# Cross attention and feed-forward of a decoder layer: half of the rotary queries ahead of the scores, statistics a step sooner, one quantising pass on ScalarE

## The chip, the cores and the metric

The kernel runs on one core of a Trainium2 chip. The metric is the device time of one execution in microseconds, as the median of several runs. One execution was also recorded by the hardware profiler; its span, from the first to the last instruction, is a little shorter than its time.

## What is computed

One decoder layer on x of 32 x 64 rows of 256 numbers (2,048 rows), fp32: a self attention over the first axis, a cross attention over 64 context rows, and a feed-forward layer with ternary weights and quantised activations. Each is added to x. The change touches the last two.

```python
x = x + _L0_attn_ref(_layernorm(x, axis=-1), L0_attn_weight_qkv, L0_attn_weight_out)
x = x + _L0_xattn_ref(_layernorm(x, axis=-1), ctx_2048, itok_BxS_0_1023, ...)
x = x + _L0_ffn_ref(_layernorm(x, axis=-1), L0_ffn_weight, L0_ffn_bias)

def _L0_xattn_ref(q, kv, seg_id, W_kvc, W_dq, W_uq, W_qr, W_uk, W_kr, W_uv, W_o):
    kv_c = kv @ W_kvc
    q_c = q @ W_dq
    q_nope = (q_c @ W_uq).reshape(b, lq, H, HD).transpose(0, 2, 1, 3)
    q_rope = (q_c @ W_qr).reshape(b, lq, H, R).transpose(0, 2, 1, 3)
    ...
    q_rope = _rope(q_rope, lq)
    k_rope = _rope(k_rope, lk)
    scores = (jnp.einsum('bhqd,bkhd->bhqk', q_nope, k_nope) + jnp.einsum('bhqr,bkr->bhqk', q_rope, k_rope)) * scale
    ...
    attn = jax.nn.softmax(scores, axis=-1)
    out = jnp.einsum('bhqk,bkhd->bqhd', attn, v).reshape(b, lq, H * HD)
    return out @ W_o

def _L0_ffn_ref(x, weight, bias):
    rms = jnp.sqrt(jnp.mean(x * x, axis=-1, keepdims=True) + EPS)
    xn = x / rms
    ...
    x_scale = jnp.max(jnp.abs(xn), axis=-1, keepdims=True) / QB
    x_q = jnp.clip(jnp.round(xn / (x_scale + EPS)), -QB, QB)
    out = jnp.einsum('bsk,nk->bsn', x_q, w_ternary)
    out = out * gamma[:, 0] * x_scale
    return out + bias
```

## The kernel before

The 2,048 rows are 16 tiles of 128. Self attention is one sweep over the tiles (`step_a`), cross attention and feed-forward together a second (`step_b`). Between them x goes to DRAM and back, since the two attentions cut the rows differently. The instructions of each engine stand in the order in which the code writes them, and semaphores hold the engines together: `wait_ge` ahead of an instruction, `then_inc` behind it. An engine runs in order, so a wait holds everything that is queued behind it.

`sweep` calls `step_b(i, p)` on each engine for i from -2 to 19, with p the parity of i. Step i works on several tiles at once, and all buffers are double. On TensorE (line 882) a full step is:

- `scores_b(i)`: scores, transposed, into half of the PSUM tensor `quad`
- `queries(i + 1, 1 - p, 0, range(2))`: the rotary queries of the next tile, 8 head pairs in two groups of 4, one PSUM bank each
- `turn_scores(i)`: the scores, which ScalarE has copied to `st`, are turned into the other half of `quad`
- `turn_p(i - 1)`: the probabilities `pn` of the tile before are turned, and ScalarE copies them to `pt`
- `transpose_x(i + 2)`: the normalised tile `xh` is turned
- `queries(i + 1, ..., 1, (0,))`: latent queries into the bank that the rotary group left free; `weigh_b(i - 1)`, the context product, which waits until VectorE has masked the scores of tile i, as they share `quad`; `q_c(i + 2)`; the second latent group
- `project_b(i - 1)` in two halves, with the quantised tile's turn between them and `feed_forward(i - 2)` behind.

VectorE (line 1105) does in a step: `finish(i - 3)` and `residual_b(i - 2)`; the statistics of tile i - 2 for the feed-forward's norm and of tile i + 2 for the attention's norm (`bn_stats`, `bn_aggr`); `rope_queries(i + 1)` for both groups, each two passes over a bank, one by cosines into `qq`, one by sines into `q_sin`; `standardise` of tile i - 2 into `h3`, its `largest` magnitude, and `standardise` of tile i + 2 into `xh`; the mask and the row maximum of tile i; `quantise(i - 2)`; `add_rope(i + 1)`; the row sum and its reciprocal. The tile names `x2`, `x2b` and `h3` are views of one tensor, which the profile calls `late`.

GpSimd (line 436) takes the reciprocal roots (`inverse_root`, `inverse_rms`), the two adds `biased` and `add_feed_forward`, `submax` (`sd`, scores less their row maximum) and `normalise` (`pn`, P). ScalarE (line 594) copies from PSUM, takes the exponentials, and `squares` for the mean square of `h3`. SP (line 374) loads tiles, stores results, and swaps the halves of `q_sin` by four DMAs into `q_sw`, for which `add_rope` waits.

## Time and profile before

| | us |
|---|---|
| median of 3 runs | 418.14 (416.94 to 418.55) |
| the profiled execution | 417.53 |
| its span | 415.4 |
| TensorE busy, matmuls | 345.9 (83%) |
| VectorE busy | 302.7 (73%) |
| ScalarE busy | 168.1 (40%) |
| GpSimd busy | 160.5 (39%) |

In the profile PE is TensorE's matmuls and PEld its weight loads, DVE is VectorE, ACT ScalarE, POOL GpSimd, SP the engine that issues most DMAs. L12 is line 12 of the kernel. A busy share is an average over the whole span; the sweep of cross attention begins near 150 us, its steps 2 to 14 fill 193 to 382 us, and there the shares are higher. The mean granted TensorE clock is 0.951 of full speed over the span. Matmul ends are modelled: the last of a group is shown to last some 0.15 us beyond the start of what follows.

### The profile page before, as it was taken

The page shows a single profiled execution, that of the slowest core. Times are in us where ns is not written, and L with a number is a line of the kernel's source. Part 1 is how long each engine was busy: PE and PEld are TensorE (multiplying, and loading weights), DVE is VectorE, ACT ScalarE, POOL GpSimd, SP SyncE. Part 2 cuts the span into 40 slices and gives each one's busy share as a digit, 9 for nine tenths or more (in the row PEclk, how much of TensorE's full clock was granted, in tenths as well). Part 3 has the DMA queues.
Part 4 walks back from the last instruction along what each step waited for, and adds up shares of the span by engine and source line. Part 5 has one row for each costly group of instructions (what it writes and reads, how often), then busy time and mean ns, then how long its engine had stood idle before and what let it go on. Part 6 is the DMA issues. An engine that isn't in the chain of part 4 may idle for free. (4 is left out here: it accounts for less than half of the span.)

```text
span 415.4 us, 10569 instructions
## 1 busy us (share of the span) xinstructions
PE 345.9 (83%) x4140; PEld 260.6 (63%) x4140; DVE 302.7 (73%) x603; ACT 168.1 (40%) x350; POOL 160.5 (39%) x214
## 2 busy tenths in 40 slices
PE   0959888988879958779999999999999999998760
PEld 0848766777658436567666676766667666674440
DVE  1257676767552555795988998898898889889853
ACT  1243434343423442434543553454356345435421
POOL 1142434343434010235363554536355453635223
PEclk9997999999985986989999999999999999999996
DMA  6670433111110122312220331132033113202000
GB/s 172 203 303 5 119 114 102 32 53 33 36 29 14 47 56 65 89 33 58 65 67 11 77 78 36 42 77 67 13 77 77 32 45 78 63 2 64 14 13 25
DMA packets 18657, 26.84 MB, mean 65 GB/s; under 512 B 5233, under 2 KB 14257, under 8 KB 18481
## 3 DMA queue, kind: packets, MB, share of 16 engines
q1 hardware_dynamic: 18176, 25.32, 22.1%
q10 hardware_dynamic: 432, 0.85, 0.8%
q8 instruction: 33, 0.54, 0.5%
q14 instruction: 16, 0.12, 0.1%
HBM read 12.53 MB, written 4.19 MB: 40 GB/s over the span
## 5 line engine op out<-in xcount | busy, mean ns | idle before, releaser
L281 POOL TENSOR_TENSOR pn<-pe,ri 128x512 f32<-128x512 f32 (+1 forms) x31 | 45.3, 1462 | 80.2 <-DVE ri L990 80.2
L273 POOL TENSOR_TENSOR sd<-sm,mx 128x512 f32<-128x512 f32 (+1 forms) x31 | 46.2, 1491 | 62.9 <-DVE mx L982 62.8
L862 PE MATMUL bank<-wvo,ctxo 128*128 128x256 f32 x256 | 62.4, 387 | 2.7 <-ACT ctxo L573 2.7
L862 PEld LDWEIGHTS bank<-wvo,ctxo 128*128 128x128 f32 x256 | 46.1, 190 | 10.4 <-ACT ctxo L573 4.7
L643 PE MATMUL bank<-xt,wqkv 128*128 128x128 f32 x256 | 39.4, 301 | 1.6 <-issue 1.1
L801 PEld LDWEIGHTS bank<-qct,wq_rope 96*128 96x128 f32 x256 | 31.5, 200 | 12.6 <-issue 11.8
L478 ACT ACTIVATE pe<-sd 128x512 f32<-128x512 f32 (+1 forms) x32 | 26.9, 840 | 28.9 <-POOL sd L273 28.7
L635 PE MATMUL bank<-ident,xh 128*128 128x128 f32 x64 | 14.2, 307 | 28.4 <-DVE xh L969 27.0
L557 ACT ACTIVATE st<-quad 128x1024 f32<-128x1024 f32 x16 | 16.4, 1023 | 52.0 <-PE quad L820 52.0
L643 PEld LDWEIGHTS bank<-xt,wqkv 128*128 128x128 f32 x256 | 33.7, 204 | 4.9 <-issue 1.4
L801 PE MATMUL bank<-qct,wq_latent 96*128 96x128 f32 x256 | 36.0, 286 | 0.0
L801 PE MATMUL bank<-qct,wq_rope 96*128 96x128 f32 x256 | 34.5, 290 | 0.4 <-ACT qct L568 0.4
L801 PEld LDWEIGHTS bank<-qct,wq_latent 96*128 96x128 f32 x256 | 33.3, 203 | 0.8 <-issue 0.8
L987 DVE TENSOR_REDUCE rs<-pe 128x16 f32<-128x512 f32 (+1 forms) x32 | 30.3, 946 | 3.9 <-ACT pe L478 3.9
L1061 DVE TENSOR_TENSOR qq<-bank,cos_t 128x512 f32<-128x512 f32 x32 | 22.0, 686 | 14.6 <-PE bank L801 14.6
L820 PE MATMUL quad<-qq,kall 64*64 64x512 f32 x256 | 31.2, 602 | 1.2 <-DVE qq L1067 1.0
L982 DVE TENSOR_REDUCE mx<-sm 128x16 f32<-128x512 f32 (+1 forms) x32 | 30.5, 953 | 1.1
L400 POOL TENSOR_TENSOR ve<-mv,ln_eps 128x1 f32<-128x1 f32 x48 | 9.2, 192 | 57.0 <-DVE mv L964 57.0
L635 PEld LDWEIGHTS bank<-ident,xh 128*128 128x128 f32 x64 | 7.9, 149 | 33.4 <-DVE xh L969 17.3
L969 DVE TENSOR_SCALAR xh<-xall,mv,rstd 128x256 f32<-128x256 f32 x32 | 13.1, 408 | 20.9 <-POOL rstd L402 20.9
L402 POOL TENSOR_TENSOR rstd<-ve,neg_half 128x1 f32<-128x1 f32 x48 | 26.4, 551 | 3.8
L434 POOL TENSOR_TENSOR rq<-vq,neg_half 128x1 f32<-128x1 f32 x16 | 8.8, 550 | 45.0 <-ACT vq L587 45.0
(113 smaller groups left out, 669.0 us busy)
## 6 DMA issues: line engine op xcount, KB each, us to landing
q_sw<-q_sin SPq DMA_DIRECT2D x64, 128.0 KB, 2.3
xall<-x SPq DMA_DIRECT2D x16, 128.0 KB
qq<-w_o SPq DMA_DIRECT2D x1, 2048.0 KB, 12.4
x_dram<-x SPq DMA_DIRECT2D x16, 128.0 KB
xall<-x_dram SPq DMA_DIRECT2D x16, 128.0 KB, 2.2
out<-res SPq DMA_DIRECT2D x16, 128.0 KB, 1.7
kall<-kall SPq DMA_DIRECT2D x8, 128.0 KB, 2.5
wqkv<-w_qkv_t ACTq DMA_DIRECT2D x2, 384.0 KB, 6.7
```

Of the source, the lines that this page charges most:

```text
L273: eng.tensor_tensor(sd[:, p, 0:m].rearrange("p (h k) -> p h k", h=H), sm[:, p, 0:m].rearrange("p (h k) -> p h k", h=H), mx[:, p, :, None]. ...
L281: eng.tensor_tensor(pn[:, p, 0:m].rearrange("p (h k) -> p h k", h=H), pe[:, p, 0:m].rearrange("p (h k) -> p h k", h=H), ri[:, p, :, None]. ...
L402: eng.tensor_tensor(rt[:, p, :], vet[:, p, :], neg_half[:, :], ALU.pow).then_inc(done, 1)
L478: eng.activation(pe[:, p, 0:H * width], sd[:, p, 0:H * width], ACT.Exp, scale=scale).then_inc(done, 1)
L635: last = eng.transpose(dst[:, k, :], xh[:, p, k * P:(k + 1) * P], ident[:, :])
L643: last = eng.matmul(dst[:, f, :], wqkv[:, k, (f0 + f) * P:(f0 + f + 1) * P], xt[:, p, k, :], start=k == 0, stop=k == KT - 1)
L801: last = eng.matmul(bank[g][:, h * P:(h + 1) * P], w[:, 4 * g + h, :], qct[:, p, :], start=True, stop=True)
L820: last = eng.matmul(quad[64 * b:64 * b + 64, s, :].rearrange("p (h q) -> p h q", h=HP), kall[rows[s], s ^ part, t, 64 * b:64 * b + 64], qq ...
L862: last = eng.matmul(b_y, ctxo[:, p, h, :], wvo[:, h, :], start=h == 0, stop=h == HP - 1)
L982: eng.tensor_reduce(mx[:, p, :], sm[:, p, 0:H * width].rearrange("p (h k) -> p h k", h=H), AX.X, ALU.max).then_inc(done, 1)
L987: eng.tensor_reduce(rs[:, p, :], pe[:, p, 0:H * width].rearrange("p (h k) -> p h k", h=H), AX.X, ALU.add).then_inc(summed, 1)
L1061: last = eng.tensor_tensor(dst.rearrange("p h (b q) -> p (h b) q", b=BPT), src, table[:, None, :].to_broadcast([P, HP, N]), ALU.mult)
```

## The change

Four things are edited, all in the second sweep.

- **TensorE** computes the first group of the next tile's rotary queries ahead of the scores, and the second behind them. In step 0 both still stand ahead.
- **VectorE** takes the statistics of the attention's norm one step sooner (tile i + 3 in step i, behind the row maximum), and GpSimd their reciprocal root behind `submax`. SP loads tile i + 3 in step i. Step -2 does tile 0 as well. The two pairs of rotary passes are parted: `finish`, both `standardise` (now `xh` first) and `largest` stand between them; `finish` stands behind the residual and the first pair.
- **Quantising**: the product of `h3` and the reciprocal root mean square, once VectorE's, is a pass of ScalarE (`scaled`), for which VectorE's first scaling pass waits. VectorE clips from above in that pass, clips from below and rounds in the next, and removes the rounding constant in the last.
- **Smaller moves**: GpSimd's two adds stand ahead of `inverse_rms`. ScalarE's `squares` stands ahead of `p_t` in all steps, where it stood behind in steps 16 and 17.

```diff
@@ SP
             def step_b(i, p):
-                if live(i + 2):
-                    load_b(i + 2, p)
+                if i == -2:
+                    load_b(0, p)
+                if live(i + 3):
+                    load_b(i + 3, 1 - p)
@@ GpSimd
             def step_b(i, p):
+                if i == -2:
+                    inverse_root(0, p, b_mean, mv, ve, b_var, rstd, b_rstd)
                 if live(i - 2):
                     inverse_root(i - 2, p, c_mean, mv3, ve3, c_var, rstd3, c_rstd)
-                if live(i + 2):
-                    inverse_root(i + 2, p, b_mean, mv, ve, b_var, rstd, b_rstd)
-                if live(i - 2):
-                    inverse_rms(i - 2, p)
                     biased(i - 2, p)
                 if live(i - 3):
                     add_feed_forward(i - 3, 1 - p)
+                if live(i - 2):
+                    inverse_rms(i - 2, p)
                 if live(i) and not softmax_on_vector(i):
                     submax(eng, i, p, N, b_max, b_exp, b_diff)
+                if live(i + 3):
+                    inverse_root(i + 3, 1 - p, b_mean, mv, ve, b_var, rstd, b_rstd)
@@ ScalarE
+            def scaled(t, p):
+                eng.wait_ge(c_rq, t + 1)
+                need(eng, c_xq, t - 1)
+                eng.activation(hc[:, p, :], h3[:, p, :], ACT.Copy, scale=rq[:, p, :]).then_inc(c_scaled, 1)
+
             def step_b(i, p):
-                first = i == 0
-                last = i >= NT
-                if live(i) and not first:
+                if live(i):
                     scores_t(i, p)
-                if live(i - 2) and not last:
+                if live(i - 2):
                     squares(i - 2, p)
-                if first:
-                    scores_t(i, p)
                 if live(i - 1):
                     p_t(i - 1, 1 - p, 0)
                     p_t(i - 1, 1 - p, 1)
-                if last and live(i - 2):
-                    squares(i - 2, p)
                 if live(i + 2):
                     x_t(i + 2, p, b_xt_ps, b_qc_ps, b_xt, b_t)
+                if live(i - 2):
+                    scaled(i - 2, p)
@@ TensorE
                 first = i == 0
+                if live(i + 1):
+                    queries(i + 1, 1 - p, 0, (0,))
                 if live(i) and not first:
                     scores_b(i, p)
                 if live(i + 1):
-                    queries(i + 1, 1 - p, 0, range(2))
+                    queries(i + 1, 1 - p, 0, (1,))
@@ VectorE, quantise
-                eng.tensor_scalar(hc[:, p, :], h3[:, p, :], rq[:, p, :], None, ALU.mult).then_inc(c_scale, 1)
+                eng.wait_ge(c_scaled, t + 1)
+
+                eng.tensor_scalar(hr[:, p, :], hc[:, p, :], xsr[:, p, :], QB, ALU.mult, ALU.min).then_inc(c_scale, 1)
                 eng.wait_ge(c_scale, steps + 4)
-                eng.tensor_scalar(hr[:, p, :], hc[:, p, :], xsr[:, p, :], ROUND, ALU.mult, ALU.add).then_inc(c_scale, 1)
-                eng.wait_ge(c_scale, steps + 5)
-                eng.tensor_scalar(hc[:, p, :], hr[:, p, :], ROUND + QB, ROUND - QB, ALU.min, ALU.max).then_inc(c_scale, 1)
-                eng.wait_ge(c_scale, steps + 6)
+                eng.tensor_scalar(hc[:, p, :], hr[:, p, :], -QB, ROUND, ALU.max, ALU.add).then_inc(c_rounded, 1)
+                eng.wait_ge(c_rounded, t + 1)
                 need(eng, c_t_ps, t - 1)
                 eng.tensor_scalar(xq[:, p, :], hc[:, p, :], -ROUND, None, ALU.add).then_inc(c_xq, 1)
@@ VectorE
-                last = i == NT + 1
-                if live(i - 3) and not last:
-                    finish(i - 3, 1 - p)
+                if i == -2:
+                    statistics(0, p, xall[:, 0, :], x1_in[p], nth(0, p), stat, mv, b_stat, b_mean, b_xh)
                 if live(i - 2):
                     residual_b(i - 2, p)
                     statistics(i - 2, p, x2[:, p, :], c_x2, i - 1, stat3, mv3, c_stat, c_mean, c_h)
-                if last:
+                if live(i + 1):
+                    rope_queries(i + 1, 1 - p, 0)
+                if live(i - 3):
                     finish(i - 3, 1 - p)
                 if live(i + 2):
-                    statistics(i + 2, p, xall[:, i + 2, :], x1_in[p], nth(i + 2, p), stat, mv, b_stat, b_mean, b_xh)
-                if live(i + 1):
-                    rope_queries(i + 1, 1 - p, 0)
-                    rope_queries(i + 1, 1 - p, 1)
+                    standardise(i + 2, p, xall[:, i + 2, :], mv, rstd, xh, b_rstd, b_xt_ps, i + 1, b_xh)
                 if live(i - 2):
                     standardise(i - 2, p, x2[:, p, :], mv3, rstd3, h3, c_rstd, c_ssq, i - 3, c_h)
                     largest(i - 2, p)
-                if live(i + 2):
-                    standardise(i + 2, p, xall[:, i + 2, :], mv, rstd, xh, b_rstd, b_xt_ps, i + 1, b_xh)
+                if live(i + 1):
+                    rope_queries(i + 1, 1 - p, 1)
                 if live(i):
                     mask_b(i, p)
                     row_max(i, p, N, b_masked, b_max)
                     if softmax_on_vector(i):
                         submax(eng, i, p, N, b_max, b_exp, b_diff)
+                if live(i + 3):
+                    statistics(i + 3, 1 - p, xall[:, i + 3, :], x1_in[1 - p], nth(i + 3, 1 - p), stat, mv, b_stat, b_mean, b_xh)
```

The order of the built programs, at three places. First TensorE at the start of a full step of the second sweep (wq_rope: rotary queries; `quad<-qq`: scores; `quad<-ident,st`: their turn). Before, and then after (its lines count from the changed file):

```order
L820 MATMUL quad<-qq,kall 64x512 x8
L801 MATMUL bank0<-qct,wq_rope 128x128 x4
L801 MATMUL bank1<-qct,wq_rope 128x128 x4
L830 MATMUL quad<-ident,st 128x128 x8
L838 MATMUL quad<-ident,pn 128x128 x8
L635 MATMUL bank2<-ident,xh 128x128 x2
```

```order
L807 MATMUL bank0<-qct,wq_rope 128x128 x4
L826 MATMUL quad<-qq,kall 64x512 x8
L807 MATMUL bank1<-qct,wq_rope 128x128 x4
L836 MATMUL quad<-ident,st 128x128 x8
L844 MATMUL quad<-ident,pn 128x128 x8
L641 MATMUL bank2<-ident,xh 128x128 x2
```

One rotary group has moved from between the scores and their turn to ahead of the scores. Next VectorE, from the statistics of a full step to its row maximum (bank0 and bank1: the two rotary groups; `late`: the feed-forward's tile). Before, and then after:

```order
L961 BN_STATS stat<-xall 128x6
L964 BN_AGGR mv<-stat 128x2
L1061 TENSOR_TENSOR qq<-bank0,cos_t 128x512
L1061 TENSOR_TENSOR q_sin<-bank0,sin_q 128x512
L1061 TENSOR_TENSOR qq<-bank1,cos_t 128x512
L1061 TENSOR_TENSOR q_sin<-bank1,sin_q 128x512
L969 TENSOR_SCALAR late<-late,mv3,rstd3 128x256
L1076 TENSOR_REDUCE mh<-late 128x1
L969 TENSOR_SCALAR xh<-xall,mv,rstd 128x256
L1051 TENSOR_TENSOR sm<-quad,window 128x1024
L982 TENSOR_REDUCE mx<-sm 128x16
```

```order
L1069 TENSOR_TENSOR qq<-bank0,cos_t 128x512
L1069 TENSOR_TENSOR q_sin<-bank0,sin_q 128x512
L1111 SCALAR_TENSOR_TENSOR ffs<-bank3,xs,gamma_b 128x256
L977 TENSOR_SCALAR xh<-xall,mv,rstd 128x256
L977 TENSOR_SCALAR late<-late,mv3,rstd3 128x256
L1084 TENSOR_REDUCE mh<-late 128x1
L1069 TENSOR_TENSOR qq<-bank1,cos_t 128x512
L1069 TENSOR_TENSOR q_sin<-bank1,sin_q 128x512
L1059 TENSOR_TENSOR sm<-quad,window 128x1024
L990 TENSOR_REDUCE mx<-sm 128x16
L969 BN_STATS stat<-xall 128x6
L972 BN_AGGR mv<-stat 128x2
```

`xh` stands behind two rotary passes and `ffs`, and ahead of the late tile; the statistics of `xall` have moved behind the row maximum. Last ScalarE in step 16, where the last tile's P is copied (`pt`) and its contexts follow (`ctxo`). Before, and then after:

```order
L563 ACTIVATE pt<-quad 128x512 x2
L584 ACTIVATE hsq,ssq<-late 128x256
L587 ACTIVATE vq<-ssq 128x1
L573 ACTIVATE ctxo<-quad 128x2x8x64
L592 ACTIVATE xqt<-bank3 128x256
```

```order
L589 ACTIVATE hsq,ssq<-late 128x256
L592 ACTIVATE vq<-ssq 128x1
L568 ACTIVATE pt<-quad 128x512 x2
L597 ACTIVATE hc<-late,rq 128x256
L578 ACTIVATE ctxo<-quad 128x2x8x64
L602 ACTIVATE xqt<-bank3 128x256
```

The squares stand ahead of the copies of P, and the new pass between these and the contexts.

## Rows read from the trace of the kernel before

**Rows 1.** Busy time by stretch: us; busy us of PE, PEld, DVE, ACT, POOL; clock.
```profile
294.98:309.54 14.56, 13.53 (x99) 9.99 (x99) 13.20 (x26) 6.70 (x13) 7.15 (x9) 1.00 0.22 56
...
367.79:382.03 14.24, 12.94 (x94) 9.38 (x93) 12.39 (x23) 6.26 (x11) 6.43 (x7) 1.00 0.19 47
```

**Rows 2.** Waits, 197 to 384: who waits, for whom; total, times, longest.
```profile
PE bank L635 <- DVE xh L969: 12.4, 12, 1.0
```

**Rows 3.** Timeline of TensorE, one step: start, us, engine, line, op, out<-in, xcount [idle].
```profile
296.85 2.05 PE L801 MATMUL bank<-qct,wq_rope 96*128 96x128 f32 x16
298.74 1.04 PE L830 MATMUL quad<-ident,st 128*128 128x128 f32 x8
299.62 1.04 PE L838 MATMUL quad<-ident,pn 128*128 128x128 f32 x8
301.68 0.44 PE L635 MATMUL bank<-ident,xh 128*128 128x128 f32 x2 [1.03 <-DVE xh L969]
303.01 1.09 PE L852 MATMUL quad<-pt,kvn 64*64 64x512 f32 x8
```

**Rows 4.** Timeline of VectorE, the same step.
```profile
296.61 0.40 DVE L961 BATCH_NORM_STATS2 stat<-xall 128x6 f32<-128x256 f32 x1
...
298.05 0.69 DVE L1061 TENSOR_TENSOR qq<-bank,cos_t 128x512 f32<-128x512 f32 x1 [0.72 <-PE bank L801]
298.66 0.68 DVE L1061 TENSOR_TENSOR q_sin<-bank,sin_q 128x512 f32<-128x512 f32 x1
...
301.22 0.40 DVE L969 TENSOR_SCALAR xh<-xall,mv,rstd 128x256 f32<-128x256 f32 x1
301.54 1.22 DVE L1051 TENSOR_TENSOR sm<-quad,window 128x1024 f32<-128x1024 f32 x1
302.80 1.22 DVE L982 TENSOR_REDUCE mx<-sm 128x16 f32<-128x1024 f32 x1
...
304.56 1.59 DVE L1089 TENSOR_SCALAR hc<-late,rq 128x256 f32<-128x256 f32 x1
306.18 0.35 DVE L1091 TENSOR_SCALAR hr<-hc,xsr 128x256 f32<-128x256 f32 x1
```

**Rows 5.** Timeline of GpSimd, the same step.
```profile
297.38 0.55 POOL L402 TENSOR_TENSOR rstd<-ve,neg_half 128x1 f32<-128x1 f32 x1
...
302.29 0.73 POOL L422 TENSOR_TENSOR late<-late,bias_b 128x256 f32<-128x256 f32 x1
...
304.10 1.90 POOL L273 TENSOR_TENSOR sd<-sm,mx 128x1024 f32<-128x1024 f32 x1 [0.39 <-DVE mx L982]
```

**Rows 6.** Timeline of all engines, the last steps.
```profile
385.12 1.09 PE L830 MATMUL quad<-ident,st 128*128 128x128 f32 x8 [1.15 <-ACT st L557]
...
395.35 1.08 ACT L563 ACTIVATE pt<-quad 128x512 f32<-128x512 f32 x2 [2.58 <-PE quad L838]
...
396.58 1.09 PE L852 MATMUL quad<-pt,kvn 64*64 64x512 f32 x8 [0.83 <-ACT pt L563]
...
397.05 0.41 DVE L969 TENSOR_SCALAR late<-late,mv,rstd 128x256 f32<-128x256 f32 x1 [0.94 <-POOL rstd L402]
...
398.15 1.01 ACT L573 ACTIVATE ctxo<-quad 128x1024 f32<-128x1024 f32 x1
...
401.65 0.27 PE L873 MATMUL bank<-ident_b,xq 128*128 128x128 bf16 x2 [0.44 <-DVE xq L1096]
...
408.43 0.85 DVE L1089 TENSOR_SCALAR hc<-late,rq 128x256 f32<-128x256 f32 x1
```

**Rows 7.** Timeline of all engines, ahead of the first scores.
```profile
158.88 2.48 SPq L372 DMA_DIRECT2D q_sw<-q_sin  x4
...
159.23 0.69 PE L635 MATMUL bank<-ident,xh 128*128 128x128 f32 x2 [1.70 <-DVE xh L969]
...
163.14 1.23 DVE L1067 TENSOR_TENSOR qq<-qq,q_sw 128x1024 f32<-128x1024 f32 x1 [3.97 <-DMA q_sw<-q_sin]
```

**Rows 8.** Instructions of line 969: count, ns min/median/max, first and last start.
```profile
L969 DVE TENSOR_SCALAR xh<-xall,mv,rstd x32: 401/411/414, 8.9 to 359.5; 128x256 f32<-128x256 f32 x32
```

## What I expect, and why

> **What bounds the kernel now.** The cross half runs as a sweep of steps, so I first read one step as a whole. The busy table by stretches [rows 1] gives 14.56 us for a full step, in which TensorE is busy 13.53 and VectorE 13.20; its granted clock is 1.00 there, the 2.4 GHz level, so the clock hides nothing. Two engines are nearly full and neither is quite full, which means that they wait for each other. The table of waits [rows 2] names one half: TensorE waits 1.0 us a step, 12 times, for VectorE's `xh`. Then the timelines of one step. TensorE runs scores from 294.98, where the stretch of [rows 1] begins, and then [rows 3] all eight rotary products at 296.85, the turn of the scores at 298.74, the turn of P at 299.62, and starts the transpose of `xh` only at 301.68. VectorE [rows 4] waits 0.72 and can't start its rotary passes before 298.05, the other half, and `xh` stands behind four of them and behind two passes on the late tile, so it starts at 301.22. That is the loop that sets 14.56: rotary product, four passes, `xh`, transpose, the rest of TensorE's step, scores, rotary product.
>
> **Part 1: `xh` leaves the loop.** After the change the statistics of a tile are taken a step sooner, and `standardise` for `xh` stands behind the first pair of rotary passes, whose product now opens the step. I set T = 0 at the start of that product. It takes half of the 1.89 us between 296.85 and 298.74, 0.945; VectorE can start its passes 1.20 after it starts (298.05 less 296.85). The second of a pair starts 0.61 behind the first and is 0.68 long [rows 4], so the pair is done at 2.5, and with `finish` (256 columns, under 0.5) behind it and `xh` (0.40) `xh` is ready by 3.3. The transpose wants it at about 5.8, so 2.5 us of cover. What goes is the gap on TensorE from the last issue of the turn of P (0.88 behind its start at 299.62, by the distance 298.74 to 299.62 of the turn of the scores, which is as long), 300.50, to 301.68: **1.18 us a step**.
>
> **Part 2: what is late next on TensorE.** Before, 1.89 us of rotary products lay between the scores and their turn, and covered ScalarE's copy `st`. Now only one group of 0.945 does. The undisturbed distance is in the tail, where nothing lies between: the scores of step 15 start at 382.03, the end of a stretch of [rows 1], and the turn, which waits for `st`, at 385.12 [rows 6]. So the turn can't start before 3.09 behind the scores. Scores take 1.87 (294.98 to 296.85) and the group 0.945, together 2.815. TensorE waits **0.275 us a step** in a place where it didn't. Net 1.18 - 0.275 = 0.905, and a step of 14.56 becomes **13.65**.
>
> **Part 3: does VectorE fit in 13.65?** Its step less its wait is 14.56 - 0.72 = 13.84. The pass `hc<-late,rq` goes to ScalarE; it holds VectorE from 304.56 to 306.18, 1.62. It is long for its size: the same pass takes 0.35 as `hr` at 306.18. It ends at 306.15, 0.15 behind the end of GpSimd's 1.90 us `sd` that began at 304.10 [rows 5]; a second case is the pass at 408.43, 0.85 long beside a short add of GpSimd [rows 6]. So this pass waits for GpSimd, and taking it away doesn't take the wait away: `hr`, of the same form, is now the first to meet `sd`. From the start of the row maximum (302.80) GpSimd's `sd` starts 1.30 later and ends at 3.20. On VectorE, the quantising pass starts 1.76 behind that row maximum, and the moved statistics come in between (0.40 at 296.61, and about 0.24 for the aggregate, 0.64), which puts `hr` at 2.40; it ends at 3.20 + 0.15 = 3.35 instead of 2.75, 0.6 more. VectorE's work is 13.84 - 1.62 + 0.6 = **12.8**, 0.85 under the new step. The edits to clipping and rounding keep the number and forms of the passes, and count nothing.
>
> The waits inside the step, at TensorE's pace: second rotary group starts at 2.82, its passes run 4.02 to 5.2, the mask (1.22) to 6.45. The context product waits for the mask and wants to start at 7.1 (turn at 4.03, turn of P 4.91, transpose 5.79, and 1.33 on as from 301.68 to 303.01). Cover 0.6. The swap of sine halves takes 4.26 from its issue to `add_rope` (158.88 to 163.14 [rows 7]), so from 5.3 to 9.6, while `add_rope` is due at 10.4: cover 0.8; once gone it costs VectorE what it is late. ScalarE's new pass `scaled` is bounded by the 0.35 of `hr` on VectorE and the 1.01 of ScalarE's copy of four times its size at 398.15 [rows 6], nearer the first; ScalarE is idle more than 7 of 14.56 us [rows 1]. Behind `scaled`, queued, are the latent copy, the contexts and `qct`; the copy then starts up to 0.15 late and the contexts (due at 8.2) not at all. I take 0. `scaled` itself waits for `rq`, behind which GpSimd now has two adds of 0.73 in front; it is needed at 6.9 and ready near 5.6. On SP the load of a tile goes out a step sooner, its wait long fulfilled: nothing.
>
> **Part 4: how many steps.** Twelve waits for `xh` [rows 2], in steps 2 to 13: 12 x 0.905 = **10.9**. Step 14 (14.24 long [rows 1]) has no `xh`; there TensorE waited because ScalarE's squares, queued ahead of P's copies, waited for the late tile's standardise behind four rotary passes. It now stands behind two. TensorE's own work in a full step is 14.56 less 1.18, 13.38; this one has 0.59 less of it (busy 12.94 against 13.53), and 0.275 of the new wait: 13.1, so **1.1** less.
> Ahead of step 2, the transpose at 159.23 waited 1.70 for the `xh` at 158.77 [rows 7]; now it doesn't, and the chain to the keys and first scores moves up with it. A 1.90 us `sd` may meet `add_rope` two steps on and take some back. Between 0 and 1.7 I take **1.4**, since TensorE is idle most of that stretch and the chain is serial.
> **Tail, a loss.** The special case that put squares behind P's copies in the last steps is gone. In step 16 `h3` is standardised at 397.05 but P's copy ran at 395.35 [rows 6]. Now the copy waits: `h3` comes 0.7 sooner, at 396.3 (0.4 for the missing pass a step before, 0.3 for a residual that stands ahead of `finish`), and what follows the squares starts 1.10 behind it, as the contexts did (398.15): P's copy at 397.4. The context product is 1.23 behind it (395.35 to 396.58) and its copy 1.15 behind that (1.20, as for the rotary group, less 0.05): 399.8 for 398.15, 1.65 late. The wait of 0.44 for `xq` at 401.65 is swallowed, and 0.1 with it in what lies between: **+1.1** at the last residual. The last quantising chain then saves the pass of 0.85 and its gap, **-0.9**, because GpSimd's adds now stand ahead of `rq` and no longer beside that pass. The tail is +0.2 in all.
>
> **Sum.** -10.9 - 1.1 - 1.4 + 0.2 = -13.2 us. The profiled execution took 417.53 (span 415.4), 0.6 under the median 418.14, so the sum gives 404.3 against the one and 404.9 against the other. I say **404.5**.
>
> **The lock, a rival.** The same stall can hit other passes. `xh` at T = 2.8 and the late tile's `h3` at 3.1 now fall beside GpSimd's two adds of 0.73: VectorE's reciprocals end a step near 12.95, normalising P (1.90) then ends near 1.4 of the next, the root (0.8; its longer half is 0.55 [rows 5]) at 2.1, and the adds start near 2.1 and 3.0. Before, both passes ran while GpSimd was idle (`xh` at 301.22, the adds from 302.29). No row shows these passes beside a long GpSimd operation: all of this form last 0.40 to 0.41 [rows 8]. Lower bound 0; upper bound, from `hc`: each waits for one whole add and 0.15, 1.76 a step. With 0 to 0.85 VectorE still fits; past that it is the bound. The middle, one add for both and a little, 1.2, gives 12.80 + 1.2 = 14.0 us a step: 12 x 0.56 = 6.7, step 14 0.8, ahead 1.4, tail +0.2: -8.7, **408.8**.
> The Trainium skill (SBUF — State Buffer, "SBUF: two separate sides") says that VectorE in a two-port mode and GpSimd take a shared pair of ports as an exclusive lock for a whole instruction; by that rule, the trace agrees for `hc`. VectorE: DVE Perf Modes, "Mode 2×_2P", counts every fp32 tensor-scalar from SBUF to SBUF among those modes, `xh` and `h3` too, which no row here shows; by it this rival is real, without it it is nothing.
>
> **The turn never waits.** If the scores' copy isn't missed (TensorE reaches the turn later than I reckon, for a cost spread in its queue), a step is 13.38, and 12 x 0.275 = 3.3 more goes: **401.2**. For it: 0.275 is small against sums of six distances. Against: 3.09 is measured with an idle engine.
>
> **Slower: both adds, and `add_rope` too.** If `xh` and `h3` wait for a whole add each (1.76), VectorE's step is 14.56, no gain; then `add_rope`, which reads two SBUF tiles, comes behind GpSimd's moved reciprocal root and waits for its 0.55, 15.1. That is 12 x 0.55 = 6.6 slower, less 1.2 ahead and in the tail, **423**. It decides from 1.76 us of stall a step. Against it: GpSimd's adds would have to meet both passes in every step, though the delay itself moves them apart.
>
> **The change doesn't do what it says**: `finish`, or the second rotary pair behind `h3`, keeps VectorE waiting so that the mask is late for the context product by what TensorE gained. It needs 0.6 + 0.9 us of delay a step, and leaves only the ends: about **416**.
>
> **Chances.** Forecast 13.65 a step 0.58; lock at 14.0 0.20; no wait at the turn 0.10; delay that eats the gain 0.06; slower 0.06. The range holds forecast, free turn and lock, with 0.6 us at each end for the guessed early and tail terms: 400.6 to 409.5. A measurement of this kernel tells about 0.5% (2 us) from no change; faster by more than that 0.89, within it 0.05, slower 0.06.
>
> **What would show it.** In the profile after: steps 13.65 apart; no wait of TensorE for `xh`; a new one of about 0.3 for `st`; `hr` near 0.93 and no 1.59 on VectorE; VectorE waiting 0.3 to 0.8 a step for TensorE; P's last copy waiting for squares. Wrong if `xh` or `h3` last over 0.5 (the lock), if the context product waits for the mask, or if `add_rope` waits for its swap.

## The result, and the profile after

The changed kernel takes 404.59 us (median of 4 runs, 400.58 to 411.64) against 418.35 (416.94 to 421.86) of the kernel before, run beside it: ratio 0.9627, 95% interval 0.9525 to 0.9729, 3.7% faster. The ratio is that of the mean times and leaves out slow executions, here the one of 411.64. The forecast was 404.5, in a range of 400.6 to 409.5. The profiled execution took 400.58 (span 398.5), so it is the fastest of the four, and it has to be read in stretches before the match means anything. First the busy table by stretches, of the kernel before, cut at the first rotary group, at the scores of step 2 and at those of step 15; columns as in [rows 1].

```profile
0.00:153.74 153.74, 121.03 (x2566) 95.14 (x2566) 86.06 (x200) 58.42 (x139) 50.39 (x76) 0.93 0.29 89
153.74:193.03 39.29, 32.91 (x206) 26.22 (x206) 26.33 (x36) 13.70 (x24) 8.39 (x8) 0.84 0.27 65
193.03:382.03 189.00, 175.34 (x1270) 129.07 (x1269) 170.34 (x321) 86.58 (x167) 91.15 (x114) 1.00 0.21 53
382.03:415.40 33.37, 16.64 (x101) 10.16 (x100) 19.94 (x47) 9.41 (x20) 10.58 (x17) 0.90 0.05 16
```

The same of the kernel after. A step now opens with a rotary group, so its second cut is that group of step 2's cycle, ahead of the scores.

```profile
0.00:147.80 147.80, 114.36 (x2566) 89.44 (x2566) 85.90 (x200) 57.50 (x139) 50.27 (x76) 0.98 0.30 94
147.80:184.85 37.05, 31.97 (x206) 25.49 (x207) 27.05 (x38) 13.71 (x24) 10.42 (x10) 0.89 0.29 69
184.85:361.88 177.03, 174.73 (x1269) 131.60 (x1267) 168.63 (x307) 91.84 (x180) 92.14 (x112) 1.00 0.23 56
...
361.88:398.50 36.62, 18.65 (x101) 11.39 (x100) 18.88 (x43) 10.70 (x23) 10.71 (x17) 0.81 0.05 15
```

- Stretch 1, self attention and what leads up to the first rotary group: **-5.94**. The change moves only a load, a root and statistics at its very end, where the way from the key products to the first rotary group takes 12.26 us before and 12.55 after. It is the same 2566 matmuls at a clock of 0.98 instead of 0.93, and no gain of the change.
- Stretch 2, ahead of step 2: **-2.24** (predicted -1.4), at a clock of 0.89 instead of 0.84.
- Stretch 3, the thirteen steps: **-11.97** (predicted -10.9 - 1.1 = -12.0). TensorE is busy 174.73 of 177.03.
- Stretch 4, the tail: **+3.25** (predicted +0.2), at a clock of 0.81.

Behind the first rotary group, then, 261.66 us became 250.70: -10.96, where the sum said -13.2. In this execution stretch 1, which was no term of the sum, more than hid a miss of 3 us in the tail; that the median came within 0.1 us of the forecast is luck.

The waits of TensorE and VectorE after, 193 to 370, in the columns of [rows 2]:

```profile
PEld quad L836 <- ACT st L562: 5.0, 13, 2.0
...
PE quad L858 <- DVE sm L1059: 0.9, 3, 0.3
...
DVE late L1080 <- PE bank L868: 0.5, 2, 0.4
```

The 12.4 us of [rows 2] are gone, and the new wait of the scores' turn for `st` is there: 13 times, one of them long, the others 0.25 each, as predicted. But the context product now waits for the mask in three steps, 0.3 at most. And a step's timeline, which answers to [rows 3 to 5]:

```profile
281.07 1.95 PE L826 MATMUL quad<-qq,kall 64*64 64x512 f32 x16
281.23 0.69 DVE L1069 TENSOR_TENSOR qq<-bank,cos_t 128x512 f32<-128x512 f32 x1
...
282.39 0.55 POOL L405 TENSOR_TENSOR rstd<-ve,neg_half 128x1 f32<-128x1 f32 x1
...
282.83 0.95 DVE L977 TENSOR_SCALAR xh<-xall,mv,rstd 128x256 f32<-128x256 f32 x1
282.90 0.72 POOL L425 TENSOR_TENSOR late<-late,bias_b 128x256 f32<-128x256 f32 x1
...
283.58 0.78 POOL L432 TENSOR_TENSOR res<-ffs,late 128x256 f32<-128x256 f32 x1
283.70 0.81 DVE L977 TENSOR_SCALAR late<-late,mv,rstd 128x256 f32<-128x256 f32 x1
284.16 0.85 PEld L836 LDWEIGHTS quad<-ident,st 128*128 128x128 f32 x8 [0.24 <-ACT st L562]
284.17 1.09 PE L836 MATMUL quad<-ident,st 128*128 128x128 f32 x8
...
285.97 0.38 PE L641 MATMUL bank<-ident,xh 128*128 128x128 f32 x2
...
288.63 1.90 POOL L274 TENSOR_TENSOR sd<-sm,mx 128x1024 f32<-128x1024 f32 x1 [2.65 <-DVE mx L990]
289.77 0.91 DVE L1099 TENSOR_SCALAR hr<-hc,xsr 128x256 f32<-128x256 f32 x1
```

The turn starts 3.10 behind the scores (3.09 predicted), `xh` is done at 283.8 and wanted at 285.97, `hr` lasts 0.91 (0.93 predicted). But `xh` lasts 0.95 and the late tile's pass 0.81, where all of this form lasted 0.40 to 0.41 before [rows 8]: **the lock is real.** Each pass lies beside one of GpSimd's adds. From the first rotary pass at 226.46 to that at 336.03, eight steps of 13.70, VectorE's timeline shows no idle time at all: `xh` and the late pass have 0.92 of stall a step there, and it is exactly full. (Over all twelve steps, the first of them included, the mean stall is 0.83.) From the scores of step 2 to those of step 14 the distances run 13.49 three times, then 13.54 to 13.86, mean 13.66.

### The profile page after: what moved, and what is told of

It reads as the page before. It is cut to its first block, busy times and chain, and to the rows that moved or that the text cites. A ratio compares the mean times of both kernels' runs of the same rounds, so it can differ in the third digit from the quotient of the medians.

```text
span 398.5 us, 10614 instructions
## 1 busy us (share of the span) xinstructions
PE 339.7 (85%) x4140; PEld 257.9 (65%) x4140; DVE 300.5 (75%) x587; ACT 173.8 (44%) x366; POOL 163.5 (41%) x214
## 4 chain that ended last, share of the span: by engine, by line
PE 50%; DVE 19%; issue 13%; POOL 11%; ACT 5%; DMA 2%; POOLq 0%; DVEq 0%; ACTq 0%
PE bank L868 14%; PE bank L807 10%; PE quad L826 6%; PE quad L858 4%; POOL pn L282 4%; POOL sd L274 4%; PE quad L836 3%; ACT st L562 3%; DVE mx L990 3%; POOL rstd L405 2%; PE bank L794 2%; DVE sm L984 2%; PE quad L844 2%; DVE sm L1059 2%; DMA xall<-x 2%
## 5 line engine op out<-in xcount | busy, mean ns | idle before, releaser
L807 PEld LDWEIGHTS bank<-qct,wq_rope 96*128 96x128 f32 x256 | 32.7, 200 | 12.8 <-issue 11.8
L649 PE MATMUL bank<-xt,wqkv 128*128 128x128 f32 x256 | 37.7, 291 | 1.3 <-issue 0.9
L807 PE MATMUL bank<-qct,wq_rope 96*128 96x128 f32 x256 | 36.8, 291 | 0.4 <-ACT qct L573 0.4
L649 PEld LDWEIGHTS bank<-xt,wqkv 128*128 128x128 f32 x256 | 32.0, 195 | 4.4 <-ACT xt L471 0.9
L977 DVE TENSOR_SCALAR xh<-xall,mv,rstd 128x256 f32<-128x256 f32 x32 | 19.1, 597 | 20.8 <-POOL rstd L405 20.8
L403 POOL TENSOR_TENSOR ve<-mv,ln_eps 128x1 f32<-128x1 f32 x48 | 10.6, 221 | 51.3 <-DVE mv L972 51.3
L405 POOL TENSOR_TENSOR rstd<-ve,neg_half 128x1 f32<-128x1 f32 x48 | 28.5, 594 | 3.8
L641 PE MATMUL bank<-ident,xh 128*128 128x128 f32 x64 | 13.0, 286 | 15.4 <-DVE xh L977 12.7
L1075 DVE TENSOR_TENSOR qq<-qq,q_sw 128x1024 f32<-128x1024 f32 x16 | 20.8, 1298 | 5.1 <-DMA q_sw<-q_sin 5.1
L679 PE MATMUL quad<-kx,qt 32*32 32x64 f32 x1024 | 14.1, 225 | 11.5 <-DVE ot L1016 10.4
```

Of the source, the lines that this page charges most:

```text
L405: eng.tensor_tensor(rt[:, p, :], vet[:, p, :], neg_half[:, :], ALU.pow).then_inc(done, 1)
L649: last = eng.matmul(dst[:, f, :], wqkv[:, k, (f0 + f) * P:(f0 + f + 1) * P], xt[:, p, k, :], start=k == 0, stop=k == KT - 1)
L807: last = eng.matmul(bank[g][:, h * P:(h + 1) * P], w[:, 4 * g + h, :], qct[:, p, :], start=True, stop=True)
```

## The experiments

All distances are from one profile each; the columns are the first rotary group's start (end of the untouched stretch), scores of step 2 to scores of step 14 (twelve steps), scores of step 15 to the end, and all behind the first rotary group. The medians come from several sets of runs. Each ratio is against the kernel before in the same set, whose median there was 415.74 to 418.35.

| kernel | first rotary | 12 steps | tail | behind it | median us | ratio (95%) |
|---|---|---|---|---|---|---|
| before | 153.74 | 174.76 | 33.37 | 261.66 | 418.35 | |
| after | 147.80 | 163.89 | 36.62 | 250.70 | 404.59 | 0.963 (0.953 to 0.973) |
| after, unedited, again | 152.78 | 164.63 | 37.11 | 254.12 | 409.52 | 0.975 (0.963 to 0.987) |
| GpSimd's adds back | 149.87 | 161.81 | 36.84 | 248.43 | 401.27 | 0.960 (0.953 to 0.967) |
| ScalarE pass undone | 150.17 | 162.37 | 37.57 | 250.13 | 402.44 (1 run) | |
| before + ScalarE pass | 153.45 | 173.72 | 34.98 | 262.35 | 417.89 (1 run) | |
| statistics undone | 151.00 | 173.34 | 38.68 | 262.90 | 415.99 (1 run) | |
| rotary order undone | 152.91 | 195.29 | 36.93 | 285.89 | 440.86 (1 run) | |
| squares back | 151.46 | 163.90 | 34.89 | 248.54 | 401.89 | 0.959 (0.951 to 0.967) |
| dummy products | 148.97 | 164.02 | 35.96 | 249.73 | 400.75 (1 run) | |
| tail mended | 149.42 | 161.83 | 31.33 | 242.98 | 396.21 | 0.954 (0.944 to 0.965) |
| same, quantising on VectorE | 149.53 | 161.84 | 32.50 | 244.47 | 395.96 | 0.947 (0.941 to 0.952) |
| `xh` turned earlier | 149.30 | 159.28 | 31.40 | 242.30 | 398.73 | 0.955 (0.950 to 0.961) |
| the same from step 2 on | 148.31 | 159.21 | 32.86 | 241.79 | 394.12 | 0.944 (0.939 to 0.950) |

**The changed kernel again, unedited.** It shows what one profile, and one median, is worth.

> The changed kernel once more, unedited. In the two profiles the stretch ahead of the first rotary product, whose code the change doesn't touch, was 153.7 us before and 147.8 after, and the rest 261.7 and 250.7. Theory (the 5.9 us are a difference between executions in how early TensorE is granted 2.4 GHz): the first stretch comes out anywhere from 147 to 155 us here, and the rest at 250.7 within 0.5. Rival (something in the changed program makes the first stretch shorter): it is 147.8 again within 1 us.

The untouched stretch took 152.78 where the same code took 147.80, and ranges from 147.8 to 153.7 over the fourteen profiles. (The two highest, 153.74 and 153.45, are those of the kernel before and of its only variant; 152.78 and 152.91 among the changed ones come close.) The other half of the expectation missed: the rest took 254.12, not 250.7 within 0.5. Of these 3.4 us, 2.2 lie ahead of step 2, where the same program took 39.23 instead of 37.05 at a clock of 0.83 instead of 0.89, and with that gained nothing on the 39.29 of before. The twelve steps repeat within 0.5%. The median of this set is 409.52 and its gain is not clear of 2%; the median of all eight executions is 407.1. So whole times differ by several us for reasons outside the change, and the column behind the first rotary group by 3. What follows is judged by the twelve steps first, and by the tail with its products' lengths beside it.

**GpSimd's adds back behind `rq`.** Is it the adds that stretch `xh` and the late pass?

```
                     inverse_root(i - 2, p, c_mean, mv3, ve3, c_var, rstd3, c_rstd)
+                    inverse_rms(i - 2, p)
                     biased(i - 2, p)
                 if live(i - 3):
                     add_feed_forward(i - 3, 1 - p)
-                if live(i - 2):
-                    inverse_rms(i - 2, p)
```

> The changed kernel with GpSimd's two adds behind the reciprocal root mean square, as they were. Theory (xh and the late tile's standardise are stretched from 0.40 to 0.80 or 0.95 because they wait for GpSimd's adds, and with that VectorE sets a step of 13.70): both passes last 0.40 again, VectorE gains 0.95 a step, and steps fall to TensorE's own 13.49, so 12 x 0.2 = 2.5 us less over steps 2 to 13. Rival (the stretch is from something else, or TensorE sets the step anyway): passes stay at 0.8, or steps stay at 13.70. The last quantising passes may meet an add again, up to 0.5 us back in the tail.

The timeline of that kernel:

```profile
297.12 0.40 DVE L976 TENSOR_SCALAR xh<-xall,mv,rstd 128x256 f32<-128x256 f32 x1
...
297.45 0.41 DVE L976 TENSOR_SCALAR late<-late,mv,rstd 128x256 f32<-128x256 f32 x1
...
299.65 1.21 DVE L1058 TENSOR_TENSOR sm<-quad,window 128x1024 f32<-128x1024 f32 x1
299.70 0.73 POOL L425 TENSOR_TENSOR late<-late,bias_b 128x256 f32<-128x256 f32 x1
```

Both passes are at 0.40 again, and the adds now lie beside the mask pass, which reads PSUM and loses nothing (1.21). All steps take 13.48 or 13.49: the stall was 0.92 in a full step, but only 0.17 of it could be had back, since TensorE's own step in this order is 13.49.

**The quantising pass back on VectorE**, with its clipping and rounding as before, all else as after.

```
             def quantise(t, p):
...
-                eng.wait_ge(c_scaled, t + 1)
...
+                eng.tensor_scalar(hc[:, p, :], h3[:, p, :], rq[:, p, :], None, ALU.mult).then_inc(c_scale, 1)
```

> The changed kernel with the quantising product back on VectorE, all orders as changed. Theory (VectorE sets the step of 13.70 after the change, and the product takes over the wait for sd): one pass of 0.35 and its gap more on VectorE, so steps of about 14.1 and 12 x 0.4 = 4.7 us more over steps 2 to 13. Rival (TensorE sets the step): steps stay near 13.6.

The theory of a fuller VectorE fell: the steps are 13.51, shorter than after. The pass costs what it should, `hc` takes over the stall (0.91) and `hr` is 0.35 behind it; yet something else got shorter:

```profile
298.13 0.40 DVE L975 TENSOR_SCALAR xh<-xall,mv,rstd 128x256 f32<-128x256 f32 x1
...
298.24 0.88 POOL L425 TENSOR_TENSOR late<-late,bias_b 128x256 f32<-128x256 f32 x1
298.45 0.82 DVE L975 TENSOR_SCALAR late<-late,mv,rstd 128x256 f32<-128x256 f32 x1
```

Here `xh` starts 0.11 ahead of GpSimd's add and keeps its 0.40, and the add waits (0.88); after, it starts 0.07 ahead (282.83 and 282.90) and lasts 0.95. The traces hold more such meetings of these two passes with an add. In all 30 in which the pass started 0.02 to 0.10 ahead of the add it lasted 0.90 to 0.97; in all 23 in which it started 0.11 to 0.17 ahead it kept its 0.40 or 0.41. The last step of the kernel with dummy products, otherwise like after, is one of the latter:

```profile
339.04 0.40 DVE L980 TENSOR_SCALAR xh<-xall,mv,rstd 128x256 f32<-128x256 f32 x1
339.15 0.88 POOL L425 TENSOR_TENSOR late<-late,bias_b 128x256 f32<-128x256 f32 x1
```

So the distance of the two starts tells who waits, and it tips between 0.10 and 0.11 us. What lies behind these 0.1 us no run shows.

**The pass alone, in the kernel before** (with its `scaled` on ScalarE, rounding and clipping as after; the rest as before).

```
             def step_b(i, p):
...
                     x_t(i + 2, p, b_xt_ps, b_qc_ps, b_xt, b_t)
+                if live(i - 2):
+                    scaled(i - 2, p)
```

> The kernel before with one part of the change alone: the product of the late tile and its reciprocal root is ScalarE's pass, and the clipping is regrouped; every order of the other work is as before. Theory (a step was set by the loop over rotary queries and xh, which holds no quantising pass): hr takes over the wait for GpSimd's sd and lasts about 1.6, VectorE saves 0.4 a step, and steps stay at 14.56. Rival (VectorE's total sets the step): steps fall by 0.4 to 14.2. In the tail the new pass stands ahead of the last contexts and waits for rq, so the stretch from the last scores to the end goes from 33.4 to between 33.5 and 36.

Twelve steps are 1.04 shorter, 0.09 each, and TensorE's wait for `xh` is that of [rows 2], 12.4 us in 12 waits. `hr` lasts 1.59 where `hc` did: the stall moved and stayed. The pass taken off VectorE lies outside the loop of rotary product, passes, `xh` and transpose. (The 0.09 has no cause shown.) And the tail is 1.6 longer:

```profile
397.52 0.51 ACT L593 ACTIVATE hc<-late,rq 128x256 f32<-128x256 f32 x1 [0.72 <-POOL rq L435]
397.94 1.00 ACT L574 ACTIVATE ctxo<-quad 128x1024 f32<-128x1024 f32 x1
399.00 3.56 PE L870 MATMUL bank<-wvo,ctxo 128*128 128x256 f32 x8 [2.92 <-ACT ctxo L574]
```

The new ScalarE pass waits for `rq` and holds the contexts queued behind it, and the product that they feed then runs 3.56 us instead of 1.99.

**The statistics back to where they were**, all else as after.

```
                     statistics(i - 2, p, x2[:, p, :], c_x2, i - 1, stat3, mv3, c_stat, c_mean, c_h)
+                if live(i + 2):
+                    statistics(i + 2, p, xall[:, i + 2, :], x1_in[p], nth(i + 2, p), stat, mv, b_stat, b_mean, b_xh)
...
-                if live(i + 3):
-                    statistics(i + 3, 1 - p, xall[:, i + 3, :], x1_in[1 - p], nth(i + 3, 1 - p), stat, mv, b_stat, b_mean, b_xh)
```

> The changed kernel with the statistics of the attention's norm back at tile i + 2, behind those of the late tile, and their root on GpSimd right behind the late tile's. Theory (the earlier statistics are needed to keep xh clear of the root): xh waits for the root, about 0.5 us, but hr, 0.64 sooner, only waits longer for sd, 1.6; VectorE's total is 0.2 to 0.6 more than 13.70 and steps are 13.9 to 14.3. Rival (statistics a step sooner change nothing, the place of the rotary group is all): steps within 0.1 of 13.70.

Nearly the whole gain is gone: after a first step of 13.70 they are 14.34 to 14.66 long, above the 13.9 to 14.3 expected. The rows say why:

```profile
293.10 0.81 DVE L976 TENSOR_SCALAR xh<-xall,mv,rstd 128x256 f32<-128x256 f32 x1 [0.21 <-POOL rstd L405]
...
297.69 1.09 PE L857 MATMUL quad<-pt,kvn 64*64 64x512 f32 x8 [1.11 <-DVE sm L1058]
...
299.23 1.59 DVE L1098 TENSOR_SCALAR hr<-hc,xsr 128x256 f32<-128x256 f32 x1
```

`hr` is 1.59 instead of 0.91. Where the moved statistics stand (0.42 and 0.18, behind the row maximum), VectorE works under GpSimd's `sd` instead of waiting for it. Without them, the full VectorE passes its 0.8 on, and the context product waits for the mask. The changed kernel's own trace has the same test in its step 13, where there is no tile left whose statistics could stand there:

```profile
330.87 0.91 DVE L1099 TENSOR_SCALAR hr<-hc,xsr 128x256 f32<-128x256 f32 x1
...
343.90 1.59 DVE L1099 TENSOR_SCALAR hr<-hc,xsr 128x256 f32<-128x256 f32 x1
```

**Both rotary groups back behind the scores**, all else as after.

```
-                if live(i + 1):
-                    queries(i + 1, 1 - p, 0, (0,))
                 if live(i) and not first:
                     scores_b(i, p)
                 if live(i + 1):
-                    queries(i + 1, 1 - p, 0, (1,))
+                    queries(i + 1, 1 - p, 0, range(2))
```

> The changed kernel with TensorE's order as before: scores, then both rotary groups. Theory (half of the rotary queries ahead of the scores is what lets VectorE start its passes at once): VectorE waits about 2 us a step for the first group, its other work of 12.8 fits behind it, and steps are 14.7 to 14.9, longer than before the change. The wait for st goes (0.28 a step). Rival (the earlier statistics and the order on VectorE carry the gain): steps stay under 14.0.

Slower than either kernel, and than expected: 14.37 in step 2, then 15.2 to 16.9. Its waits, 193 to 400, and its busy table:

```profile
DVE qq L1067 <- PE bank L807: 25.4, 13, 2.0
PE quad L858 <- DVE sm L1057: 23.9, 13, 2.1
```

```profile
240.00:280.00 40.00, 34.85 (x246) 27.41 (x238) 30.48 (x57) 17.28 (x36) 17.38 (x23) 0.91 0.16 40
```

VectorE waits 2.0 for the rotary product, then brings the mask 2.1 too late for TensorE; and in most steps the granted clock falls to 0.90, where both kernels have 1.00. The two steps of 15.17 had 1.00, those of 16.65 to 16.86 had 0.90, so the clock costs 1.5 us a step of these. The direction was expected; the clock was not.

**Squares back behind P's copies in the last steps**, the special case that the change had dropped.

```
-                if live(i - 2):
+                if live(i - 2) and i < NT:
                     squares(i - 2, p)
...
+                if live(i - 2) and i >= NT:
+                    squares(i - 2, p)
```

> The changed kernel with ScalarE's squares behind P's copies again in steps 16 and 17. Theory (squares ahead of the copies made TensorE wait 3.6 us, its clock fell, and the products behind ran at half speed): the stretch from the last scores to the end, 36.6 us after the change and 33.4 before, falls to about 32.5; the context product of the last tile lasts 1.09 instead of 1.98 and the output product's first half 1.99 instead of 3.38; the kernel is 3 to 4 us faster. Rival (the tail is longer for another reason, such as GpSimd's adds ahead of the reciprocal root or the new ScalarE pass): it stays above 35 us.

The tail is 34.89, 1.7 shorter, and still 1.5 longer than before; 32.5 was expected. The context product starts on time (379.28) but the contexts now wait behind squares and `scaled`, as in the pass alone; the output product starts after 2.78 us without work and lasts 2.88.

**Dummy products in the gap.** Seven products of 128x256, read by nobody, ahead of the last context product; the order is that of after, so P's copy still waits for squares. It asks how much of the tail is the clock.

```
+                if i == NT:
+                    for _ in range(7):
+                        eng.matmul(bank[0][:, 0:E], ident[:, :], wvo[:, 0, :], start=True, stop=True)
```

> The changed kernel with seven products of 128x256 into an unused PSUM bank ahead of the last tile's context product (about 3.2 us of work in a gap of 3.6; their result is read by nobody). Squares stay ahead of the copies. This parts the delay from the clock. If the clock costs 2.3 us and the delay about 1, the last context product and output product are back to 1.1 and 2.0 us, and the stretch from the last scores to the end is 34.3 instead of 36.6. If the clock didn't matter it stays at 36.6 or grows.

The last turn of P to the last residual: 9.08 before (394.66 to 403.74), 13.11 after, 10.97 with the dummies (376.48 to 387.45). First the rows of after:

```profile
374.14 1.09 PE L844 MATMUL quad<-ident,pn 128*128 128x128 f32 x8
...
376.13 0.80 DVE L977 TENSOR_SCALAR late<-late,mv,rstd 128x256 f32<-128x256 f32 x1 [0.53 <-POOL rstd L405]
...
376.97 0.42 ACT L589 ACTIVATE hsq<-late 128x256 f32<-128x256 f32 x1 [4.45 <-DVE late L977]
...
377.62 1.07 ACT L568 ACTIVATE pt<-quad 128x512 f32<-128x512 f32 x2
...
378.83 1.98 PE L858 MATMUL quad<-pt,kvn 64*64 64x512 f32 x8 [3.60 <-ACT pt L568]
...
381.95 3.38 PE L868 MATMUL bank<-wvo,ctxo 128*128 128x256 f32 x8 [1.13 <-ACT ctxo L578]
...
387.25 0.42 DVE L1080 TENSOR_TENSOR late<-bank,xall 128x256 f32<-128x256 f32 x1 [7.06 <-PE bank L868]
```

Then those with the dummies:

```profile
377.35 3.19 PE L910 MATMUL bank<-wvo,ident 128*128 128x256 f32 x14
...
381.30 1.09 PE L858 MATMUL quad<-pt,kvn 64*64 64x512 f32 x8 [0.77 <-ACT pt L568]
...
383.52 1.99 PE L868 MATMUL bank<-wvo,ctxo 128*128 128x256 f32 x8 [1.13 <-ACT ctxo L578]
```

The order and its delay are the same, the products are at full speed: 1.09 and 1.99 for 1.98 and 3.38. So of the 4.0 us, 2.1 are clock and 1.9 delay. (The tail as a whole is 35.96, where 34.3 was expected. It gains only 0.66, as in this execution an earlier output product ran 3.35 us with no long gap before it.) Which products the clock hits varies. In the unedited repeat, the context product behind the same gap ran at full speed, and only the output product was slow:

```profile
386.73 1.09 PE L858 MATMUL quad<-pt,kvn 64*64 64x512 f32 x8 [3.61 <-ACT pt L568]
388.95 3.78 PE L868 MATMUL bank<-wvo,ctxo 128*128 128x256 f32 x8 [1.13 <-ACT ctxo L578]
```

In all eight profiles with 2.8 to 3.8 us without work ahead of the last tile's context or output product, the first half of that output product takes 2.88 to 3.78. The dummies have one profile only, but it is the only one of this order in which that half took 1.99.

**The tail mended**: GpSimd's adds back behind `rq`; in the last steps ScalarE takes P's copies, squares, contexts and only then `scaled`; the last add ahead of the roots.

```
+                if last:
+                    biased(i - 2, p)
...
-                if live(i - 2):
+                if live(i - 2) and i < NT:
                     scaled(i - 2, p)
...
                     contexts(i - 1, 1 - p)
+                if live(i - 2) and i >= NT:
+                    scaled(i - 2, p)
```

> The changed kernel with GpSimd's adds behind the reciprocal root mean square, and in the last steps ScalarE's order: copies of P, squares, contexts, then the new pass (in the last step GpSimd adds the bias ahead of its roots). Theory: steps of 13.49 as with the adds behind; no wait of TensorE over 1.5 us between the last scores and the last quantised tile, its clock stays up, and the stretch from the last scores to the end is 32 to 33 us, against 36.6 after the change. Rival (squares and the new pass were not what made the tail long): it stays over 34.5. Together 5 to 6 us less than the changed kernel.

The tail is 31.33, 5.3 less than after and 2.0 less than before; from the last turn of P to the last residual it is 8.29. **The same with the quantising pass on VectorE** and no `scaled` (the edit of `quantise` is shown above):

> The mended kernel (adds behind, squares behind P's copies at the end) with the quantising product back on VectorE: the changed orders without the ScalarE pass. Theory (TensorE's 13.49 is the bound once no pass meets the adds; VectorE has 13.70 - 0.95 + 0.4 = 13.15 of work): steps stay at 13.49 and only the tail differs, by under 1.5 us. Rival (the ScalarE pass pays): steps of 13.6 or more.

Same steps (161.84 against 161.83), a tail 1.2 longer, medians that can't be told apart. All the last products ran at full speed in both tails, so the 1.2 are not the clock's. The pass on ScalarE, one of the change's parts, is worth nothing in the steps here and about 1 us at the end, where the chain is serial, and that only once it no longer stands ahead of the contexts.

**`xh` turned ahead of the scores' turn**, on top of the mended tail: the wait for `st` is now TensorE's last one in a step, and the transpose could fill it.

```
                     scores_b(i, p)
+                if live(i + 2):
+                    transpose_x(i + 2, p, b_xh, c_x2, i - 1, b_t, b_xt_ps)
...
-                if live(i + 2):
-                    transpose_x(i + 2, p, b_xh, c_x2, i - 1, b_t, b_xt_ps)
```

> The kernel with adds behind and mended tail, and in addition TensorE's transpose of xh ahead of the turn of the scores. Theory (the turn waits about 0.28 us a step for ScalarE's st, and xh is ready 2 us before it is wanted): the transpose of 0.22 us fills the wait, steps go from 13.49 to 13.27, 12 x 0.22 = 2.6 us less than the 396.2 of the mended kernel. Rival (what looks like a wait is the engine's switch between operand forms and stays): steps stay at 13.49.

Steps of 13.27, 0.22 less, as long as the transpose; but step 1 loses 2 us, so that all behind the first rotary group is only 0.7 less (and the median, 398.73, is no lower than the 396.21 of the mended tail). There `xh` is late and now stands in front of the scores' turn:

```profile
177.29 0.69 PE L648 MATMUL bank<-ident,xh 128*128 128x128 f32 x2 [2.63 <-DVE xh L984]
```

**The same from step 2 on** (`i >= 2` for the early place, `i < 2` for the old one).

> The kernel with the transpose of xh ahead of the turn of the scores, but only from step 2 on; in steps 0 and 1, where VectorE comes late and the early transpose made TensorE wait 2.6 us for xh, it keeps its place. Theory: the stretch from the first rotary product to the scores of step 2 is 37.7 us again instead of 39.5, steps are 13.27, the part behind the first rotary product is 240.5 us (242.3 with the early transpose everywhere, 243.0 with none). Rival (the loss of step 1 comes back elsewhere): 242 us or more.

The early loss is gone, and 394.12 is the fastest of all, 5.6% under the kernel before. Its tail was to be 31.4 and came out 32.86:

```profile
373.64 3.40 PE L875 MATMUL bank<-wvo,ctxo 128*128 128x256 f32 x8 [1.14 <-ACT ctxo L581]
```

The mended tail has the same product behind the same 1.14 us without work at 2.00. So the clock also falls in one execution and not in another where nothing in the code differs.

## Why the prediction was right, and where it was not

The time was forecast right by terms that mostly held, by one that didn't, and by luck. The luck is in the stretches that depend on the clock: the same program gave medians of 404.59 and 409.52, and -10.96 and -7.54 behind the first rotary group against one profile of before, where the sum had -13.2. Two of the prediction's own signs of being wrong appeared, passes of over 0.5 us and a context product that waits for the mask.

**Parts 1 and 2 held, and nearly to the hundredth.** The gap of 1.18 at `xh` is gone, the turn waits 0.25, a step went from 14.56 to a mean of 13.66 (13.65 predicted), the twelve steps and step 14 together gave 11.97 of 12.0, and 11.22 in the repeat. But the match has two errors in it. TensorE's own step is 13.49, not 13.65: compared with [rows 3] the distance from the transpose to the context product is 1.21 and not 1.33, that from there to the scores, less the rotary group, 6.39 and not 6.53, while that group takes 0.99 and not 0.945 and the turn of P follows 0.93 and not 0.88 later. And VectorE, not TensorE, sets most of the steps.

**Part 3 was right in its sum and wrong in its conclusion.** VectorE's work without the lock on `xh` and `h3` is 12.78 (13.70 with no idle, less 0.92), for 12.8 predicted; `hr` took over the stall as worked out (0.91). That VectorE would wait 0.3 to 0.8 a step for TensorE is what failed: it has 0.92 more to do than the forecast gave it. **The rival of the lock** named that mechanism and place with a middle of 1.2 a step; measured are 0.45 on `xh` and 0.38 on `h3`, the mean over twelve steps, and 0.92 together where VectorE is full. What kept it from costing 4 us is that VectorE's slack was 0.85, almost the whole of it. The prediction gave both bounds (0 and 1.76) and the point from which it decides, which is where the answer lay; it should have put the likeliest case there, since `hc` in [rows 4] had already shown this kind of pass behind a GpSimd instruction. The Trainium skill (VectorE: DVE Perf Modes, "Mode 2×_2P") counts fp32 `tensor_scalar` passes from SBUF to SBUF among the two-port modes, and its example has a constant as the scalar; this case's runs agree for passes with two per-partition scalars, 0.40 against 0.80 to 0.96. The mask's wait, a "cover 0.6", appeared as 0.3 in three steps of thirteen: that cover was used up by the same stall.

**Part 4: step 14** came out at its size. **The early stretch** gave -2.24 for -1.4, beyond its upper bound of 1.7, and -0.06 in the repeat; its size hangs on the clock (before, one profile at 0.84) and is not settled. The feared meeting is there, `add_rope` at 168.07 lasts 2.48 beside `sd` at 167.57 instead of 1.22, and was paid for.

**The tail is the term that was mis-sized: +3.25 for +0.2.** From the scores of step 15 to the last residual it took 25.37 instead of 21.71, +3.66 for a predicted +1.1. The delay of P's copy behind the squares was predicted, and what is left for it is the predicted 1.1: 0.4 came on top as the late pass lasted 0.80 beside the add, and the 2.1 of the clock were not in the sum at all, although every gap in it was. The last quantising chain gave 0.4 (11.66 to 11.25 from the last residual to the end) and not 0.9, since GpSimd's adds moved beside the late pass there too, an effect the lock part had described for the steps and not carried to the end.

**The rivals that fell**: the turn does wait (13 times); no step from step 2 on was slower than before; the change does what it says. Its parts don't add: either of the two large ones without the other leaves almost nothing (a mean of 14.45 a step against 14.56) or loses (16.27), and the ScalarE pass alone gives 0.09 a step. Shown by experiment are the lock, the statistics' share, the rotary order's, the pass's, and, with one profile each, clock and delay in the tail. Not tested by itself is VectorE's new order, with `xh` in front and the two pairs of rotary passes parted: every changed kernel here has it. Open are what lies behind the 0.1 us that decide who waits, and why the clock fell in one of two equal tails.

## What to carry to other kernels

When an instruction has been waiting for another engine's lock, taking it away hands the wait to the next of its kind; put there what wasn't blocked (here the statistics, 0.64 us for nothing), and put GpSimd's passes beside VectorE's passes from PSUM. When an order is loosened at the steady state, read the drain once more, queue by queue: a pass that waits for a late value must not stand ahead of a copy that TensorE needs, and a long gap there was paid twice here, in time and in the clock of what followed. And cut the profile at the first instruction that the change touches before comparing totals: here 5.9 of the 16.9 us between two profiles were not the change's. Then profile the same program twice: what is left differed by 3.4 us.

## What the runs showed of the hardware

- A VectorE pass over 256 fp32 columns with two per-partition scalars, SBUF to SBUF, takes 0.40 us alone and mostly 0.80 to 0.97 beside a GpSimd add of 0.72; one with a single such scalar 0.35 and up to 1.59 beside a subtraction of 1.90. The batch statistics (0.42), the row maximum (1.22) and the mask from PSUM (1.21) are the same beside GpSimd's work or not. It works both ways: the add waits too (0.88), and GpSimd's one-column add `ve`, 0.19 elsewhere, lasts 1.17 beside `add_rope` (at 169.43).
- Which of the two waits went by the distance of their starts: started 0.02 to 0.10 us ahead of the add, VectorE's pass took 0.90 to 0.97 (30 of 30); 0.11 to 0.17 ahead, 0.40 or 0.41 (23 of 23).
- After 3.6 us without work TensorE's next products ran at about half speed (1.98 for 1.09, 3.38 for 1.99, granted clock 0.81 in that stretch, between the two levels of 1.2 and 2.4 GHz); in a repeat of the same program the first of them kept its 1.09 and the second took 3.78; with products in the gap both kept their length. After 1.14 us, the output product ran at 2.00 in one execution and at 3.40 in another of the same tail.
